# A fused mixer, attention and feed-forward layer: one exponential for key tiles 1 and 2, preloaded mixer banks, merged projections, postponed division

## The chip, the cores and the metric

The kernel runs on the 8 cores of one Trainium2 chip. Each core takes one of 8 batch elements and does the same work on it; nothing is sent between cores. The metric is device time in microseconds (us) of the slowest core. A core has TensorE (PE, matrix products into the PSUM banks), VectorE (DVE), ScalarE (ACT), GpSimd (POOL) and the queue engine SyncE (SP), which run their own instruction streams and wait for one another through counting semaphores.

## What is computed

Per batch element, a mixer over 256 image tokens of width 256 and a text branch of 77 tokens give a sequence of S = 333 rows. Causal attention with 16 heads of 16 follows, then a gated feed-forward of width 768. Cut to what matters here:

```python
# mixer (256 rows)
ew = jnp.exp(w_bias * local_mask); ek = jnp.exp(k)
num = einsum('ts,nsd->ntd', ew, ek * v); den = einsum('ts,nsd->ntd', ew, ek)
y = sigmoid(q) * num / den
h = y @ out_w + out_b + _flatten(x)            # then a norm with gain and shift
# text branch: embedding, causal convolution, softmax over 64 features -> 77 rows
# attention on _layernorm(h), 16 heads of 16, causal softmax over 333 keys
scores = einsum('bhtc,bhkc->bhtk', q, k) * 0.25
attn = softmax(where(causal, scores, -inf)); out = einsum('bhtk,bhkc->bhtc', attn, v) @ Wo.T
h = h + out
h = h + (silu(n @ Wg.T) * (n @ Wu.T)) @ Wd.T   # n = _layernorm(h)
```

## The kernel before, in words

The instruction streams of all engines are written out by hand, one block each (`block.sync`, `block.gpsimd`, `block.scalar`, `block.vector`, `block.tensor`). Within an engine the order is fixed; between engines only semaphores order the work. The PSUM memory is held as four double banks `PAIRS[0..3]` (banks 0 to 7). The 333 rows are split in `TILES` of 128, 128 and 77 rows.

**Mixer.** TensorE makes the k, v and q projections (L786, L791), then 32 instructions of weighted averages (L798: denominators of both tiles, then numerators). `input_and_bias` (L822) writes the input rows and the bias into the banks `MIXED`: a matrix product of the transposed input `xs` with `res_w`, which holds an identity and, below it, the bias. `mixer_out` (L828) adds the output projection of `yT` on top. `yT` comes from DVE's reciprocals of the denominators (L518), POOL's products with the sigmoid (`gate`, L309) and DVE's product with the numerators (`average`, L513).

**Norms.** `Norm` sums on DVE, POOL takes the inverse root (L315), and DVE applies it (L553, `att.apply`). TensorE turns each normalised tile (`columns`, L880), ACT or DVE copies it to `xlnT` (L411, L610), and TensorE projects queries and keys per tile (`first_projections`, L860). Between them stand filling products (`keep_warm`, L775) with nothing to compute.

**Attention.** The queries and keys are split in a 16-bit high half (ACT, L418) and a low half (DVE, `low_halves`, L619), and stacked so that one product in 16 bits has nearly full precision. Stacks of pairs 0, 1, 3 and 5 are made by TensorE (`stack`, L913, L915) and copied by ACT (L422, L429); those of pairs 2, 4, 6 and 7 by SP's transfers (L260). Heads are worked in eight pairs. The order is the list `UNITS`, which the blocks of PE, DVE, ACT and POOL walk alike: M (scores by query, for the row maxima; TensorE L929, DVE L631), X (turning the maxima, `maxima_to_rows`, L942), T (scores by key, L954, exponentials on ACT L458, causal zeroes on POOL L353), V (weighted values, L965), P and W (projections of the second half and of the values), Q and K (stacks), F (filling products), O (out projection, L983). In each unit a number gives the pair and f the half: f = 0 is key tile 0, f = 1 the key tiles 1 and 2. The maxima of a pair are split by three small POOL instructions (`split_max`, L337, L339, L341); after X, DVE adds them to the queries (`shift_queries`, L641). X of pair 0 writes its result into bank 6, which belongs to `PAIRS[3]`, where the second half of the query and key projections stands. So `maxima_to_rows` has, before its first instruction:

```python
if pr:
    pe.wait_ge(s["shifted"], pr)
else:
    pe.wait_ge(s["low_ready"], 4)
```

`low_ready` counts the low halves: 4 means that both of the second half of the features are done. Behind X of pair 0 on TensorE stand Q of pair 3 (which waits for the same count) and M of pair 2. On DVE, `shift_queries(0)` follows the low halves and stands before the maxima of pair 2.

After the weighted values of a group of four heads DVE turns them (`turn_values`, L649), inverts the sums (`invert_sums`, L653), multiplies (`normalise`, L660) and turns them back (L668). Then come the out projection, the third norm and the feed-forward (L1050 to L1094), which the change doesn't touch.

## Time and profile before

| | us |
|---|---|
| median of 3 runs | 76.34 (76.03 to 77.78) |
| profiled execution, whole | 77.1 |
| its span, slowest core (core 1) | 75.4 |
| spans of cores 0 to 7 | 73.9, 75.4, 74.9, 74.6, 74.2, 74.3, 73.8, 74.1 |
| granted clock of cores 0 to 7, share of full speed | 1.000, 0.977, 0.977, 0.977, 0.977, 0.999, 1.000, 0.995 |

| engine | busy us | share of the span |
|---|---|---|
| PE | 64.1 | 85% |
| DVE | 52.8 | 70% |
| POOL | 31.4 | 42% |
| ACT | 30.1 | 40% |

The profile shows one execution on its slowest core. The chain is the work that ended last, followed back from the end: at each step to what released it, or to the instruction ahead of it on its engine. An operation is told as engine, line, out<-in; `banks` is a PSUM bank. Times are from the start of the span. 1.7 us of the execution lie outside the span.

### The profile page before, as it was taken

Reading aid. Unit: us, or ns where it says so; the run is one execution under the profiler, and the core shown is the slowest. Engines: PE = TensorE matmul, PEld = TensorE weight load, DVE = VectorE, ACT = ScalarE, POOL = GpSimd, SP = SyncE. Lnnn points to the kernel's source line nnn. Section 1 sums busy time; section 2 is a strip of 40 time slices with the busy share of each in tenths; the row PEclk is TensorE's granted clock in tenths of the full one; section 3 lists DMA queues with packets and bytes.
Section 4 is the critical chain, followed back from the end, with each engine's and each line's share of the span. In section 5 each row is a group of like instructions: output and inputs, shape, how many; then the busy total and the mean of one; then the engine's idle time right before and its main releaser. Section 6 shows DMA issues by size and latency. Waiting matters only on the chain.

```text
span 75.4 us, 1624 instructions; the slowest of 8 cores (73.8 to 75.4 us)
## 1 busy us (share of the span) xinstructions
PE 64.1 (85%) x534; PEld 42.0 (56%) x534; DVE 52.8 (70%) x201; ACT 30.1 (40%) x76; POOL 31.4 (42%) x87
## 2 busy tenths in 40 slices
PE   5996999974999988998798994987999499999910
PEld 2385699952359956853253453423663286777900
DVE  4710799089872258977979999976679966955750
ACT  0432730115211442445797663678000136864300
POOL 5179724225481000330667885787203500744400
PEclk9999999999569999999999999999999999999999
DMA  0749703986598751011111100000000000000014
GB/s 2 141 110 231 242 0 86 298 322 227 88 163 175 114 117 38 11 34 34 38 42 28 34 11 0 0 9 0 4 0 0 0 9 0 0 0 0 0 43 138
DMA packets 4222, 5.26 MB, mean 70 GB/s; under 512 B 1149, under 2 KB 3158, under 8 KB 4214
## 3 DMA queue, kind: packets, MB, share of 16 engines
q1 hardware_dynamic: 3438, 3.73, 16.8%
q0 software_dynamic: 320, 1.20, 9.3%
q10 hardware_dynamic: 456, 0.23, 1.3%
q8 instruction: 4, 0.07, 0.4%
q14 instruction: 4, 0.03, 0.2%
HBM read 5.48 MB, written 0.34 MB: 77 GB/s over the span
## 4 chain that ended last, share of the span: by engine, by line
PE 45%; DVE 25%; ACT 8%; DMA 7%; issue 6%; POOL 2%; SPq 2%; DVEq 1%; ACTq 0%
DVE masked L631 12%; PE banks L1078 8%; DMA wb_sb<-in_wbt 7%; PE banks L860 5%; PE banks L798 5%; PE banks L1094 5%; PE banks L775 5%; ACT probs L458 3%; PE banks L965 3%; PE banks L822 2%; PE banks L929 2%; DVE st_f L537 2%; SPq L229 2%; ACT KS L429 1%; DVE hs L709 1%
## 5 line engine op out<-in xcount | busy, mean ns | idle before, releaser
L631 DVE CUSTOM_DVE_ANT_0 masked<-banks,causal 111x111 bf16<-111x111 f32 (+2 forms) x48 | 15.7, 382 | 1.9 <-PE banks L929 1.9
L458 ACT ACTIVATE probs<-banks 128x666 f32<-128x666 f32 (+2 forms) x24 | 11.1, 510 | 3.8 <-PE banks L954 3.8
L353 POOL TENSOR_SCALAR_AFFINE_SELECT probs<-probs 128x256 f32<-128x256 f32 (+1 forms) x24 | 8.8, 386 | 4.8 <-ACT probs L458 4.4
L775 PE MATMUL banks<-const-bfloat16-1.0 128*128 128x512 bf16 x26 | 9.8, 522 | 0.8 <-PEq L1168 0.8
L360 POOL TENSOR_TENSOR hTl<-hh,hTh 128x333 f16<-128x333 f32 x5 | 4.0, 803 | 6.4 <-ACT hTh L478 6.3
L337 POOL TENSOR_SCALAR mhl<-mx 111x6 f16<-111x6 f32 x8 | 2.1, 258 | 10.2 <-DVE mx L631 10.0
L860 PE MATMUL banks<-xlnT,wqkv_sb 128*128 128x128 f32 (+1 forms) x48 | 6.3, 281 | 0.0
L965 PE MATMUL banks<-probs,V 128*32 128x333 f32 (+2 forms) x96 | 5.8, 344 | 0.4 <-ACT probs L458 0.4
L860 PEld LDWEIGHTS banks<-xlnT,wqkv_sb 128*128 128x128 f32 x48 | 5.7, 191 | 0.7 <-ACT xlnT L411 0.5
L954 PE MATMUL banks<-QS,KS 64*128 64x333 f16 (+2 forms) x48 | 4.9, 255 | 1.3 <-DVE QS L641 0.8
L1078 PE MATMUL banks<-xfl,wgu_sb 128*128 128x333 f16 x20 | 5.8, 306 | 0.0
L1078 PE MATMUL banks<-xfh,wgu_sb 128*128 128x333 f16 x20 | 5.7, 305 | 0.0
L929 PE MATMUL banks<-KS,QS 64*111 64x111 f16 (+2 forms) x48 | 5.2, 273 | 0.5 <-ACT KS L429 0.4
L775 PEld LDWEIGHTS banks<-const-bfloat16-1.0 128*128 128x128 bf16 x26 | 3.0, 123 | 4.6 <-issue 3.7
L954 PEld LDWEIGHTS banks<-QS,KS 64*128 64x128 f16 (+1 forms) x48 | 1.9, 103 | 4.9 <-ACT probs L458 2.6
L747 DVE SCALAR_TENSOR_TENSOR ag<-tg,banks 128x333 f32<-128x333 f32 x6 | 3.0, 501 | 2.3 <-ACT tg L474 2.3
L466 ACT CAST xfh<-banks 128x256 f16<-128x256 f32 (+1 forms) x3 | 1.0, 347 | 7.7 <-PE banks L1050 7.6
L798 PEld LDWEIGHTS banks<-ew,ekv 128*128 128x128 f32 x32 | 3.6, 192 | 0.6 <-ACT ekv L374 0.6
L798 PE MATMUL banks<-ew,ekv 128*128 128x128 f32 x32 | 3.8, 278 | 0.1
L929 PEld LDWEIGHTS banks<-KS,QS 64*111 64x111 f16 x48 | 2.5, 127 | 2.4 <-ACT probs L458 0.9
L631 DVE DVE_READ_ACCUMULATOR2_ANT mx<- 111x1 f32 x48 | 3.9, 80 | 0.0
L315 POOL TENSOR_TENSOR rs_f<-ve_f,nhalf 128x1 f32<-128x1 f32 (+1 forms) x3 | 1.7, 598 | 5.1 <-DVE ve_f L547 5.1
(131 smaller groups left out, 134.4 us busy)
## 6 DMA issues: line engine op xcount, KB each, us to landing
wqkv_sb<-in_wqkv_t SPq DMA_DIRECT2D x1, 768.0 KB, 6.4
wgu_sb<-in_wgu POOLq DMA_DIRECT2D x1, 768.0 KB, 9.1
sel_sb<-in_select SPq DMA_DIRECT2D x1, 512.0 KB, 7.3
wd_sb<-in_wd POOLq DMA_DIRECT2D x1, 384.0 KB, 5.9
xs<-in_x_mix SPq DMA_DIRECT2D x2, 128.0 KB, 4.0
wb_sb<-in_wbt SPq DMA_DIRECT2D x2, 128.0 KB, 5.3
outw_sb<-in_outw SPq DMA_DIRECT2D x1, 256.0 KB, 4.8
rows_sb<-in_rows SPq DMA_DIRECT2D x1, 256.0 KB, 4.7
```

Source lines behind the costliest of these rows:

```text
L353: g.affine_select(out=blk, in_=blk, compare_op=ALU.is_ge, fill=0.0, base=0, pattern=[[0, 2], [1, rows]], channel_multiplier=-1).then_inc(s ...
L360: g.tensor_tensor(hTl[:, c, :], hh[:, c % 2, :], hTh[:, c, :], ALU.subtract).then_inc(s["h_lo"], 1)
L458: a.activation(probs[0:rows, pr, :, QOFF[kt]:QOFF[kt] + QW[kt]], pair[0:rows, :].rearrange("p (e w) -> p e w", e=2)[:, :, off:off + QW[kt] ...
L631: last = v.tensor_tensor_reduce(masked[0:QT, e, at:at + cols], pair[0:QT, 512 * e + off:512 * e + off + cols], causal[0:QT, 3 * QT - cols: ...
L775: mm(dst, ones[:, 0:P], ones, start=True, stop=True)
L798: last = mm(dst, ekv[:, kt, nd, P * c:P * c + P], ew[:, kt, P * t:P * t + P], start=(kt == 0), stop=(kt == 1))
L860: last = mm(dst[:, t0:t0 + cols], wqkv_sb[:, qk, kc, P * c:P * c + P], xlnT[:, kc, t0:t0 + cols], start=(kc == 0), stop=(kc == CH - 1))
L929: last = mm(dst[:, off:off + QT * (t + 1)], QS[r, pr, QT * t:QT * t + QT], KS[r, pr, 0:QT * (t + 1)], start=(n == 0), stop=True, skip_grou ...
L954: last = mm(pair[0:rows, off:off + QW[kt]], KS[r, pr, t0:t0 + rows], QS[r, pr, t0:S], start=(n == 0), stop=True, skip_group_check=True)
L965: last = mm(WV[g][32 * j:32 * j + 32, t0:S], V[0:rows, kt, 4 * g + j, :], probs[0:rows, 2 * g + j // 2, j % 2, QOFF[kt]:QOFF[kt] + QW[kt]] ...
L1078: last = mm(dst[:, 0:S], wgu_sb[:, gu, kc, P * c:P * c + P], x[:, kc, :], start=(kc == 0 and x is xfh), stop=(kc == CH - 1 and x is xfl))
L1094: return mm(DOWN[t][0:rows, 0:MODEL], x[:, k, t0:t0 + rows], wd_sb[:, k, :], start=(k == 0 and x is hTh), stop=(k == HC - 1 and x is hTl), ...
```

## The change

Seven things are done at once.

1. The mixer's input comes a second time as rows (`xf`, 256 KB, fifth in SP's queue) and the bias as a full tile (`outb_sb`, 128 KB in place of 64 KB). POOL adds them (`xfb`), TensorE clears the two banks with one product of ones each, ACT copies `xfb` over it, and `mixer_out` adds on top. `input_and_bias` and `res_w` go.
2. POOL's zeroing of `V` moves behind the gates, of which it keeps three; the fourth is DVE's.
3. The second norm's first tile is applied by ACT, with a bias `nmr` made by POOL.
4. `first_projections` takes tiles 1 and 2 in one go of 205 columns, once both are copied.
5. The low halves of the second half of the features are POOL's. ACT copies the two projections from PSUM (`qk_copy`) for it.
6. Scores by key of tile 2 use 128 keys, the last 51 of them zeroes in `KS`, so that one exponential covers key tiles 1 and 2.
7. The split of the last pair's maxima is DVE's, in two instructions, and the divisions of the first group of heads come after it.

```diff
 def read_out(unit):
-    return {"P": ("low_ready", 2 * pr + 2), "M": ("row_max", 2 * pr + f + 1),
+    return {"P": ("qk_copied", 2) if pr else ("low_ready", 2), "M": ("row_max", 2 * pr + f + 1),
...
             load(wb_sb[:, :, P:L], wbt[:, :, P:L], "loaded_wb_rest")
+            load(xf[:, :, :], x_rows, "loaded_xf")
             load(pos_sb[:, :], pos, "loaded_pos")
...
-            load(KS[3:P:4, 1:HPAIRS, :], key_rows, "loaded_key_rows")
+            sp.wait_ge(s["key_ends"], 1)
+            load(KS[3:P:4, 1:HPAIRS, 0:S], key_rows[:, :, 0:S], "loaded_key_rows")
...
+            pool.wait_ge(s["loaded_outb"], 16)
+            pool.wait_ge(s["loaded_xf"], 16)
+            for t in range(2):
+                g.tensor_tensor(xfb[:, t, :], xf[:, t, :], outb_sb[:, :], ALU.add).then_inc(s["xfb_ready"], 1)
...
+            for t, c in ((0, 0), (0, 1), (1, 0)):
+                gate(t, c)
+
             g.memset(V[:, :, :, :], 0.0).then_inc(s["zeros_ready"], 1)
...
-            for t in range(2):
-                for c in range(CH):
-                    gate(t, c)
...
+            inverse_root("att", 0, 1, ve_a, rs_a)
+            pool.wait_ge(s["att_rstd"], 1)
+            g.tensor_scalar(nmr[:, :], mv_a[:, 0, 0:1], rs_a[:, 0:1], -1.0, ALU.mult, ALU.mult) \
+                .then_inc(s["att_moved"], 1)
...
+            def low_halves_1():
+
+                for qk, (hi, lo) in enumerate(((q_hi, q_lo), (k_hi, k_lo))):
+                    pool.wait_ge(s["high_ready"], qk + 3)
+                    pool.wait_ge(s["qk_copied"], qk + 1)
+                    g.tensor_tensor(lo[:, 1, :], qk_copy[:, qk, :], hi[:, 1, :], ALU.subtract).then_inc(s["low_ready"], 1)
+
             for u in UNITS:
                 kind, pr, f = u
-                if kind == "M" and f == 1:
+                if kind == "M" and f == 1 and pr < HPAIRS - 1:
                     split_max(pr)
+                if u == ("M", 1, 1):
+                    low_halves_1()
...
+            for t in range(2):
+                act.wait_ge(s["xfb_ready"], t + 1)
+                act.wait_ge(s["mixed_cleared"], t + 1)
+                a.copy(MIXED[t], xfb[:, t, :]).then_inc(s["input_there"], 1)
...
+            act.wait_ge(s["att_moved"], 1)
+            act.wait_ge(s["resid_ready"], 1)
+            a.activation(xln[:, 0, :], resid[:, 0, :], ACT.Identity, bias=nmr[:, 0:1], scale=rs_a[:, 0:1]) \
+                .then_inc(s["first_applied"], 1)
...
                     a.copy(dst[:, pr, :], PAIRS[(0, 3)[pr]][:, 512 * qk:512 * qk + S]).then_inc(s["high_ready"], 1)
+                    if pr:
+                        a.copy(qk_copy[:, qk, :], PAIRS[3][:, 512 * qk:512 * qk + S]).then_inc(s["qk_copied"], 1)
...
-                    for kt in ((0,), (1, 2))[f]:
-                        rows, off = TILES[kt][1], (0, 0, QW[1])[kt]
-                        a.activation(probs[0:rows, pr, :, QOFF[kt]:QOFF[kt] + QW[kt]],
-                                     pair[0:rows, :].rearrange("p (e w) -> p e w", e=2)[:, :, off:off + QW[kt]],
-                                     ACT.Exp, scale=HD ** -0.5).then_inc(s["exp_done"], 1)
+                    cols = slice(0, S) if f == 0 else slice(S, PW)
+                    a.activation(probs[:, pr, :, cols],
+                                 pair[:, :].rearrange("p (e w) -> p e w", e=2)[:, :, 0:cols.stop - cols.start],
+                                 ACT.Exp, scale=HD ** -0.5).then_inc(s["exp_done"], 1 + f)
...
+            v.memset(KS[:, :, S:3 * P], 0.0).then_inc(s["key_ends"], 1)
...
+            v.tensor_tensor(gd[:, 1, P:2 * P], rden[:, 1, P:2 * P], sg[:, 1, P:2 * P], ALU.mult) \
+                .then_inc(s["last_gate"], 1)
...
-            att.apply(0, 1, resid[:, 0, :], xln)
...
+            def split_last_max():
+
+                pr = HPAIRS - 1
+                dve.wait_ge(s["row_max"], 2 * HPAIRS)
+                dve.wait_ge(s["mt_tr"], pr - 1)
...
+                v.tensor_scalar(hi, m, -1.0 / BIG, None, ALU.mult).then_inc(s["last_hi"], 1)
+                dve.wait_ge(s["last_hi"], 1)
+                v.scalar_tensor_tensor(out=lo, in0=hi, scalar=BIG, in1=m, op0=ALU.mult, op1=ALU.add) \
+                    .then_inc(s["maxima_ready"], 3)
...
                     row_max(u, PAIRS[place(u)])
-                    if u == ("M", 1, 1):
-                        low_halves(1)
-                    if u == ("M", 6, 0):
-                        invert_sums(0)
...
-                    elif u == ("M", 6, 1):
-                        normalise(0)
                     elif u == ("M", 7, 1):
-                        turn_values(1)
+                        split_last_max()
+                        invert_sums(0)
                 elif u == ("X", HPAIRS - 1, 0):
                     shift_queries(pr)
+                    normalise(0)
+                    turn_values(1)
...
             denominators(0)
+            pe.wait_ge(s["ekv_ready"], 2)
+            for t in range(2):
+
+                mm(MIXED[t], ones[:, 0:P], ones[:, 0:MODEL], start=True, stop=True).then_inc(s["mixed_cleared"], 1)
             denominators(1)
...
-            input_and_bias(0)
-            input_and_bias(1)
...
-                if n < 2:
-                    pe.wait_ge(s["xt_copied"], n + 1)
-                else:
+                pe.wait_ge(s["xt_copied"], n + 1)
+                if n:
                     pe.wait_ge(s["xt_copied_last"], 1)
-                last = project(PAIRS[0][:, 512 * qk:512 * qk + S], qk, 0, *TILES[n])
-                if n == 2:
+                last = project(PAIRS[0][:, 512 * qk:512 * qk + S], qk, 0, *((0, P), (P, S - P))[n])
+                if n:
...
-                        last = mm(pair[0:rows, off:off + QW[kt]], KS[r, pr, t0:t0 + rows], QS[r, pr, t0:S],
+                        last = mm(pair[:, off:off + QW[kt]], KS[r, pr, t0:t0 + P], QS[r, pr, t0:S],
```

Three places show the new order. POOL's stream between the setup and the maxima of the third pair, where the two subtractions come in; `mhl` and `mbig` are the parts of the split maxima. Before:

```order
L337 TENSOR_SCALAR mhl<-mx 111x6
L339 TENSOR_SCALAR mbig<-mhl 111x6
L341 TENSOR_TENSOR mhl<-mx,mbig 111x6
L353 AFFINE_SELECT probs<-probs 128x2x128
L337 TENSOR_SCALAR mhl<-mx 111x6
```

Now (L348, L350 and L352 are the same split, L373 the same select):

```order
L348 TENSOR_SCALAR mhl<-mx 111x6
L350 TENSOR_SCALAR mbig<-mhl 111x6
L352 TENSOR_TENSOR mhl<-mx,mbig 111x6
L359 TENSOR_TENSOR q_lo<-qk_copy,q_hi 128x333
L359 TENSOR_TENSOR k_lo<-qk_copy,k_hi 128x333
L373 AFFINE_SELECT probs<-probs 128x2x128
```

The subtractions stand behind the split of pair 1. What waits for them on TensorE is the same as before, in the changed kernel:

```order
L909 MATMUL banks<-wqkv_sb,xlnT 128x256 x4
L985 MATMUL banks<-ident_h,mhl 128x111 [waits low_ready,maxima_ready]
L985 MATMUL banks<-ident_h,mhl 128x111 x2
L956 MATMUL banks<-q_hi,sel_sb 128x333 [waits high_ready,stacked,low_ready]
L958 MATMUL banks<-q_lo,sel_sb 128x333 [waits low_ready]
```

L985 is X of pair 0, and its wait for `low_ready` is kept. TensorE's stream in the mixer, before:

```order
L798 MATMUL banks<-ew,ekv 128x128 x16
L822 MATMUL banks<-res_w,xs 128x64 x8
L839 MATMUL banks<-ident,resid 64x77
L828 MATMUL banks<-outw_sb,yT 128x256 x2
```

and now:

```order
L846 MATMUL banks<-ew,ekv 128x128 x4
L865 MATMUL banks<-const-bfloat16-1.0 128x256 x2
L846 MATMUL banks<-ew,ekv 128x128 x12
L881 MATMUL banks<-ident,resid 64x77
L874 MATMUL banks<-outw_sb,yT 128x256 x2
```

Eight products are gone ahead of the output projection, and two short ones come in among the averages. DVE's stream from the last row maxima on, before:

```order
L641 TENSOR_TENSOR QS<-QS,banks 128x333
L649 STREAM_TRANSPOSE valT<-banks 128x352
L641 TENSOR_TENSOR QS<-QS,banks 128x333
L653 RECIPROCAL denr<-valT 128x11
L660 TENSOR_TENSOR headT<-valT,denr 128x11x16
```

and now:

```order
L679 TENSOR_TENSOR QS<-QS,banks 128x333
L716 TENSOR_SCALAR mhl<-mx 111x6
L718 SCALAR_TENSOR_TENSOR mhl<-mhl,mx 111x6
L691 RECIPROCAL denr<-valT 128x11
L679 TENSOR_TENSOR QS<-QS,banks 128x333
L698 TENSOR_TENSOR headT<-valT,denr 128x11x16
L687 STREAM_TRANSPOSE valT<-banks 128x352
```

The two small instructions stand behind the shift of pair 6, and the first group's reciprocal and product have moved here from between the maxima of pairs 6 and 7.

## Rows read from the trace of the kernel before

**Rows 1.** Page of core 1, its first line: span, and the cores' range.

```profile
span 75.4 us, 1624 instructions; the slowest of 8 cores (73.8 to 75.4 us)
```

**Rows 2.** Chain of waits, core 1: start us, us, what.

```profile
8.71 3.84 PE banks L798 x32
12.55 1.73 PE banks L822 x16
23.92 2.83 PE banks L860 x24
45.41 0.14 DVE denr L653
46.58 0.25 DVE headT L660
48.77 0.26 POOL mhl L337
49.70 0.32 PE banks L942 x3
```

**Rows 3.** Timeline, DVE: start us, us, instruction, xcount [idle before, releaser].

```profile
7.51 0.94 DVE L497 TENSOR_TENSOR wbm<-wb_sb,mask_sb 128x256 f32<-128x256 f32 x2 [3.48 <-DMA wb_sb<-in_wbt]
12.03 0.40 DVE L513 TENSOR_TENSOR yT<-gd,banks 128x256 f32<-128x256 f32 x1
```

**Rows 4.** Issues to landing (page), and the issue of that load on SP's timeline.

```profile
outw_sb<-in_outw SPq DMA_DIRECT2D x1, 256.0 KB, 4.8
4.02 0.38 SPq L229 DMA_DIRECT2D outw_sb<-in_outw  x1
```

**Rows 5.** Groups by form, POOL: count | busy us, mean ns | idle before.

```profile
L360 POOL TENSOR_TENSOR hTl<-hh,hTh 128x333 f16<-128x333 f32 x5 | 4.0, 803 | 6.4 <-ACT hTh L478 6.3
L309 POOL TENSOR_TENSOR gd<-rden,sg 128x128 f32<-128x128 f32 x4 | 1.8, 454 | 3.0 <-DVE rden L518 3.0
```

**Rows 6.** Timeline, DVE, the copy of normalised tile 2.

```profile
23.96 0.32 DVE L610 COPY xlnT<-banks 128x154 f32<-128x154 f32 x1 [1.24 <-PE banks L880]
```

**Rows 7.** Timeline, POOL, the split of pair 1's maxima, first and last of three.

```profile
32.58 0.25 POOL L337 TENSOR_SCALAR mhl<-mx 111x6 f16<-111x6 f32 x1 [0.93 <-DVE mx L631]
33.24 0.21 POOL L341 TENSOR_TENSOR mhl<-mx,mbig 111x6 f16<-111x6 f32 x1
```

**Rows 8.** Timeline, PE, before and at X of pair 0.

```profile
31.30 1.99 PE L867 MATMUL banks<-wqkv_sb,xlnT 128*128 128x256 f32 x8
33.47 0.31 PE L942 MATMUL banks<-ident_h,mhl 111*128 111x111 f16 x3 [0.17 <-POOL mhl L341]
```

**Rows 9.** Groups by form, ACT: the exponentials of key tiles 0 and 1.

```profile
L458 ACT ACTIVATE probs<-banks 128x666 f32<-128x666 f32 x8 | 5.8, 726 | 2.5 <-PE banks L954 2.5
L458 ACT ACTIVATE probs<-banks 128x410 f32<-128x410 f32 x8 | 4.1, 514 | 1.2 <-PE banks L954 1.2
```

**Rows 10.** Timeline, ACT and POOL: the last pair's exponentials and selects.

```profile
51.23 1.41 ACT L458 ACTIVATE probs<-banks 128x666 f32<-128x666 f32 x3 [0.25 <-PE banks L954]
52.03 1.20 POOL L353 TENSOR_SCALAR_AFFINE_SELECT probs<-probs 128x256 f32<-128x256 f32 x3 [0.46 <-ACT probs L458]
```

**Rows 11.** Timeline: selects on POOL, and two products of two SBUF operands on DVE.

```profile
49.57 2.00 POOL L353 TENSOR_SCALAR_AFFINE_SELECT probs<-probs 128x256 f32<-128x256 f32 x5
50.55 0.40 DVE L660 TENSOR_TENSOR headT<-valT,denr 128x176 f32<-128x176 f32 x1
53.09 0.34 DVE L660 TENSOR_TENSOR headT<-valT,denr 128x176 f32<-128x176 f32 x1
```

**Rows 12.** Page of core 1: 40 slices of 1.9 us, PE busy, granted clock.

```profile
PE   5996999974999988998798994987999499999910
PEclk9999999999569999999999999999999999999999
```

**Rows 13.** Timeline, PE: the six filling products, core 1, then core 0.

```profile
18.78 2.74 PE L775 MATMUL banks<-const-bfloat16-1.0 128*128 128x512 bf16 x6
...
18.32 1.48 PE L775 MATMUL banks<-const-bfloat16-1.0 128*128 128x512 bf16 x6
```

More of the change, by code:

```diff
@@ L129, in build @@
         xs = sb("xs", [P, 2, H4, P])
-        res_w = sb("res_w", [P, H4, F])
+        xf = sb("xf", [P, 2, MODEL])
+        outb_sb = sb("outb_sb", [P, MODEL])
+        xfb = sb("xfb", [P, 2, MODEL])
         wkvq_sb = sb("wkvq_sb", [P, 3 * F])
@@ L318, in _ @@
             pool.wait_ge(s["sg_ready"], 1)
-            for t in range(2):
-                for c in range(CH):
-                    gate(t, c)
+            for t, c in ((0, 0), (0, 1), (1, 0)):
+                gate(t, c)
+            g.memset(V[:, :, :, :], 0.0).then_inc(s["zeros_ready"], 1)
+            pool.wait_ge(s["zeros_ready"], 1)
+            for b in range(2):
+                g.memset(V.rearrange("p t (c b j) w -> p t c b j w", b=2, j=4)[:, :, :, b, :, HD * (1 - b)], 1.0) \
+                    .then_inc(s["zeros_ready"], 1)
             inverse_root("mix", 0, 1, ve_m, rs_m)
@@ L440, in _ @@
             high_halves(0)
+            act.wait_ge(s["key_ends"], 1)
             act.wait_ge(s["zeros_ready"], 3)
@@ L813, in _ @@
             denominators(0)
+            pe.wait_ge(s["ekv_ready"], 2)
+            for t in range(2):
+                mm(MIXED[t], ones[:, 0:P], ones[:, 0:MODEL], start=True, stop=True).then_inc(s["mixed_cleared"], 1)
             denominators(1)
-            pe.wait_ge(s["ekv_ready"], 2)
             numerators(0)
             numerators(1)
-            def input_and_bias(t):
-                for h in range(H4):
-                    mm(MIXED[t][:, F * h:F * h + F], xs[:, t, h, :], res_w[:, h, :], start=(h == 0), stop=False,
-                       skip_group_check=True)
             def mixer_out(t):
+                pe.wait_ge(s["input_there"], t + 1)
                 pe.wait_ge(s["y_ready"], t + 1)
@@ L897, in _ @@
             columns(2)
-            for n in range(1, 3):
-                for qk in range(2):
-                    first_projections(n, qk)
+            for qk in range(2):
+                first_projections(1, qk)
             def projections(c, t):
@@ L948, in scores_by_key @@
                 pe.wait_ge(s["shifted"], pr + 1)
+                if pr == 0:
+                    pe.wait_ge(s["key_ends"], 1)
                 for n, kt in enumerate(((0,), (1, 2))[f]):
```

52 lines of the change are left out of this document (28 added, 24 removed).

## The prediction

> **What bounds the kernel now.** I read the page first, for the span of the slowest core: 75.4 us [rows 1]; the profiled execution took 77.1 us, so 1.7 us lie around the span. The median of the three runs is 76.34, 0.76 below the profiled one. The sum is made against 77.1 and its difference carried to 76.34.
>
> Then I read the chain of waits [rows 2], for who holds the end in each place the change touches. The reader is to see four owners. In the mixer it is TensorE without a gap: 32 averages (3.84 us), then the 16 instructions of `input_and_bias` (1.73 us). Around 24 us it is TensorE again, with 24 projection instructions in 2.83 us. In the attention it is DVE, and `denr` and `headT` of the first group stand in the chain (0.14 and 0.25 us). After the last row maxima it is POOL: the split begins at 48.77 and X of pair 7 starts at 49.70, 0.93 us later.
>
> Third come the timelines, around each of these places, for what comes next if the owner gets out of the way.
>
> **1. Mixer banks: -1.51 us.** Removed from the chain are 1.73 us [rows 2]. Two clearing products of 256 columns come in; six filling ones of 512 columns take 1.48 us at full clock [rows 13], about 0.22 us from one to the next, so one of half the columns is 0.11, both 0.22. TensorE would be free for `mixer_out(0)` at 12.55 + 0.22 = 12.8, where it starts after 14.28 now. Is its other input there? `yT` of tile 0 is done at 12.03 + 0.40 = 12.43 [rows 3]. The rows `xf` are issued one place ahead of `pos_sb`; the output weights, of the same 256 KB, are issued at 4.02 and take 4.8 us to land [rows 4], so `xf` should land between 8.1 and 8.8. POOL's two additions of 256 columns lie between its forms of 128 and 333 columns (454 and 803 ns) [rows 5], some 0.67 us each: done by 10.2. The copies on ACT, idle there, are done by about 11.2. All of it hides under the averages; that cover has 1.5 us in it. The zeroing of `V` and the fourth gate hide likewise, in the wait for `mixer_out(0)`.
>
> **2. More to load: +0.1 us.** The masked weights start when their transfer lands, at 7.51 after 3.48 us of idling [rows 3]. The bias tile is 64 KB larger and is in flight then, on another queue. Nothing more than nothing at one end; at the other, the rate of the output weights' load (256 KB in 4.8 us [rows 4]) would make 64 KB cost 1.2 us if nothing overlapped, but that load ran among others and is mostly latency. I take 0.1, near the lower end, because the transfers of `xf` itself stand behind the masked weights in the same queue. `key_ends` costs nothing: it falls into DVE's 3.48 us of idling.
>
> **3. Norm and merged projections: -0.1 us.** The 24 instructions in 2.83 us are 0.118 us each [rows 2]. Sixteen of them (tiles 1 and 2) take 1.89 us; the eight that replace them have 205 columns for 128 and take at most 0.118 x 205/128 = 0.189 each, 1.51 us. But tile 1 starts at 23.92 now, and the merged ones must wait for the copy of tile 2, which ends at 23.96 + 0.32 = 24.28 [rows 6]. 23.92 + 1.89 = 25.81 and 24.28 + 1.51 = 25.79: the same. DVE has one apply less in front of tiles 1 and 2, which helps only where TensorE isn't the late one; on this core it is. Bounds: 0.4 less (one apply) and 0.3 more (ACT and `nmr` in place of DVE).
>
> **4. Low halves on POOL: +1.65 us.** This is the step that decides. X of pair 0 waits for `low_ready` 4. Now TensorE comes from the value products (start 31.30, 1.99 us, so 33.29) and X starts at 33.47 [rows 8]: DVE's low halves are ready when TensorE is. In the changed kernel POOL first splits the maxima of pair 1, from 32.58 to 33.24 + 0.21 = 33.45 [rows 7], and only then subtracts twice. The same form, 128x333 in 16 bits from 32, takes 803 ns on POOL [rows 5]. 33.45 + 0.05 + 2 x 0.80 = 35.1, and X starts at 35.12 instead of 33.47. Behind it in TensorE's stream stand Q of pair 3 and M of pair 2; on DVE `shift_queries(0)` stands in front of the maxima of pair 2. So both engines stop, DVE spends waiting what it no longer subtracts, and since DVE is the chain's owner from there to 48.7, what is lost stays lost. ACT's two more copies fall where it waits for the value products. Bounds: 1.2 (if POOL is quicker than its form says) and 1.8.
>
> **5. DVE relieved, last maxima, exponentials: -0.55 us.** `denr` and `headT` leave the chain, 0.39 us. The last split: X waits 0.93 us for it now; two small instructions on DVE of about `denr`'s 0.14 us each, with a handover between, after a shift that stood there anyway, take it to some 0.5, so 0.4 less. That makes 0.8, but ACT is right behind. One exponential covers 564 elements instead of 410 and 154. From 666 in 726 ns and 410 in 514 ns [rows 9] the slope is 0.83 ns per element and the fixed part 174 ns, so the merged one takes 641 ns. Three in a row take 1.41 us now [rows 10]; two would take about 0.726 + 0.641 - 0.06 = 1.31, 0.1 less per pair. ACT's wait before the last pair is 0.25 us [rows 10], and that is all the idle time there is to take back. What ACT itself can gain at the end is 0.14 (`denr` ahead of the pairs still to come) + 0.25 + two or three times 0.1 = 0.6 to 0.7. The last select now has to wait for the longer exponential, which gives 0.1 back. I take 0.55. Mid-way the 0.1 per pair is worth nothing, because DVE covers it.
>
> **Sum.** -1.51 + 0.1 - 0.1 + 1.65 - 0.55 = -0.41 us: profiled execution 76.7, median 76.34 - 0.41 = **75.9 us**.
>
> **A rule against the change.** While POOL ran five selects without a gap (49.57 to 51.57), a DVE product of two SBUF operands took 0.40 us, against 0.34 where POOL soon goes idle [rows 11]: a neighbour costs 0.06 us. The Trainium skill, "SBUF — State Buffer", section "SBUF: two separate sides", says that VectorE and GpSimd take a shared pair of ports exclusively, so that a VectorE instruction with two SBUF inputs waits for a whole GpSimd instruction that reads SBUF, and the other way round. By that rule the trace's 0.06 is too little, and the second instruction of the new split could wait out a select.
>
> **Rivals.**
> - *The low halves cost nothing.* If the pause at X were caught up later, or were not there, step 4 falls away and the time is 75.9 - 1.65 = 74.3. For it: DVE idles now and then before 39 us. Against: each of those pauses waits for TensorE or ACT, and they are behind X too. 0.12.
> - *The pause lets TensorE's clock fall* (slower than before). TensorE would stand still from 33.3 to 35.1. On this core the page shows a slice with 0.4 busy and then two slices at 0.5 and 0.6 of the clock, that is the 1.2 GHz level [rows 12]; the six filling products took 2.74 us there and 1.48 us on core 0, 1.26 us more [rows 13]. The same at 35 us, with the stacks of pair 3 and the scores of pair 2 next in the chain, gives 75.9 + 1.3 = 77.2. It decides from a price of 0.41 us on. Against: 2 us of unbroken work stand ahead of the pause. 0.15.
> - *The input rows land late.* Beyond 10.3 us POOL's gates slip behind the additions, and `yT` follows. With 0.6 us of delay for `mixer_out(0)`: 76.5. 0.1.
> - *The clock holds on the core that now loses it*: in the text branch the fall costs up to 1.26 us [rows 13], and then other cores, now up to 1.6 us ahead of it [rows 1], end last. 75.9 - 0.8 = 75.1. 0.08.
> - *The shared ports*: one select, 0.40 us (2.00 us in five [rows 11]), in front of the last X: 76.3. 0.05.
>
> **How the numbers follow.** The forecast, 75.3 to 76.4 by the bounds of steps 2, 3 and 5, has 0.5. The range takes in late rows, the ports, the held clock and most of the fallen clock: 74.8 to 77.2. Below it is nearly all of the first rival (0.1), above it half of the second and whatever I haven't seen (0.1). A measurement of this kernel tells about 2% from no change, 1.5 us: faster is below 74.8, slower is above 77.9. Faster 0.14, the first rival and some of the fourth; slower 0.05, a clock that falls for longer; the same 0.81.
>
> **What would show it.** Step 1: `mixer_out` within 0.1 us of the last average, and everything to the filling products 1.4 to 1.5 us earlier. Step 2: the masked weights' product on the slowest core later than now, or not. Step 3: the merged products start as the copy of tile 2 ends, and the first stack starts 1.51 + 8 x 0.118 = 2.45 us later or a little less. Step 4: on TensorE an idle time of about 1.8 us in front of X of pair 0, ended by POOL's `k_lo`, and DVE idle from the last maximum of pair 1 to its shift. If that idle time is under 0.5 us, the forecast is wrong by more than 1 us. Step 5: X of pair 7 within 0.6 us of the last maximum, and ACT without a pause over the last two pairs. The second rival would show as a granted clock of 0.5 in a slice after X.

## The result

The changed kernel takes **80.02 us** (median of 4, 79.58 to 80.82) where the kernel before takes 76.65 (76.03 to 77.78): 1.045 times as long, interval 1.033 to 1.057. Slower, by 3.4 us. Forecast were 75.9 us, a range up to 77.2, and 0.05 for slower. (The 76.34 of the prediction is the median of the first three of the same four executions of before.) Medians here and below take in every timed execution, while ratios and their intervals leave out those in which the cores of one half of the chip ran over 1% longer than the other half at a lower clock, or which lay over 1.5% above the fastest.

The page after, of its slowest core, core 0 (the profiled execution took 79.86 us, span 78.1; 1.76 us lie around it):

```profile
span 78.1 us, 1596 instructions; the slowest of 8 cores (74.1 to 78.1 us)
PE   5999799757979799099999998699799499999920
POOL 3095298656600014801735288657500620573400
PEclk9999999999999999955555899999999999999998
```

These are 40 slices of 1.95 us. [Rows 12] show two slices at the lower level of TensorE's clock (1.2 GHz), around 20 us. Here there are five of them and the edge of a sixth, from 33 us on, and they are not in the text branch but in the middle of the attention. TensorE is busy there by nine tenths and more: low clock and full work at once.

The list of cores (span, mean granted clock) divides the eight:

```profile
core 0: 78.1 us, clock 0.931
core 1: 74.6 us, clock 0.994
core 2: 77.9 us, clock 0.934
core 3: 74.1 us, clock 0.993
core 4: 76.0 us, clock 0.973
core 5: 74.3 us, clock 0.994
core 6: 77.7 us, clock 0.934
core 7: 77.3 us, clock 0.952
```

Core 4 was low in the text branch, for 3.4 us, as cores of the kernel before are: that gives a mean of 0.97 to 0.98. Cores 0, 2 and 6 were low for 10.2 us after X of pair 0 and core 7 for 6.8. Cores 1, 3 and 5 kept the clock, and at 74.1 to 74.6 us they are within the range of the cores of before (73.8 to 75.4, [rows 1]). Without the four that lost the clock in the attention, core 4 would end last, at 76.0: they make 2.1 of the 2.7 us by which the slowest span has grown (75.4 to 78.1).

**The place.** X of pair 0, on TensorE, core 0 (low afterwards) and then core 3 (not), with what stands behind it:

```profile
33.21 0.44 PE L985 MATMUL banks<-ident_h,mhl 111*128 111x111 f16 x3 [1.99 <-POOL k_lo L359]
33.45 0.49 PE L956 MATMUL banks<-q_hi,sel_sb 128*128 128x333 f16 x1
34.14 0.53 PE L972 MATMUL banks<-KS,QS 64*111 64x111 f16 x4
...
32.50 0.31 PE L985 MATMUL banks<-ident_h,mhl 111*128 111x111 f16 x3 [1.99 <-POOL k_lo L359]
32.65 0.31 PE L956 MATMUL banks<-q_hi,sel_sb 128*128 128x333 f16 x1
33.03 0.36 PE L972 MATMUL banks<-KS,QS 64*111 64x111 f16 x4
```

In [rows 8] X waits 0.17 us for the split. It now waits 1.99 us for `k_lo`, on all eight cores. Both cores stand still for the same time; the three rows take 0.44 to 0.53 us on the one and 0.31 to 0.36 on the other. POOL on core 0 shows why the wait is that long, and DVE what stands behind it:

```profile
30.70 0.25 POOL L348 TENSOR_SCALAR mhl<-mx 111x6 f16<-111x6 f32 x1 [0.95 <-DVE mx L669]
31.36 0.22 POOL L352 TENSOR_TENSOR mhl<-mx,mbig 111x6 f16<-111x6 f32 x1
31.51 0.78 POOL L359 TENSOR_TENSOR q_lo<-qk_copy,q_hi 128x333 f16<-128x333 f32 x1
32.24 0.82 POOL L359 TENSOR_TENSOR k_lo<-qk_copy,k_hi 128x333 f16<-128x333 f32 x1
...
33.69 0.33 DVE L679 TENSOR_TENSOR QS<-QS,banks 128x333 f16<-128x333 f16 x1 [3.08 <-PE banks L985]
```

The split comes first and then two subtractions of about 0.80 us, as [rows 5, 7] had it. DVE stands idle for 3.08 us, and then owns the chain.

**The price.** Busy time in 10.3 us from X of pair 0 on, core 0 and then core 3 (PE, PEld, DVE, ACT, POOL, each with its instructions; granted clock; DMA):

```profile
33.21:43.51 10.30, 10.11 (x54) 3.60 (x55) 5.98 (x35) 5.04 (x11) 3.50 (x12) 0.50 0.13 32
...
32.50:42.80 10.30, 9.30 (x103) 4.12 (x103) 9.07 (x53) 7.22 (x14) 5.62 (x19) 1.00 0.12 32
```

On core 3 DVE and TensorE are both nearly full, and 103 products get through. On core 0 TensorE is full with 54, and DVE falls from 9.07 to 5.98 us of work: TensorE has become the bound. From X of pair 0 to X of pair 7 core 3 takes 15.85 us (32.50 to 48.35) and core 0 takes 19.21 (33.21 to 52.42): **3.36 us for 10.2 us of low clock**, 0.33 us per us. Core 2 took 19.11 us with 10.2 low, core 6 18.86, and core 7 18.08 with 6.8: 0.29 to 0.33 per us. The filling products of [rows 13] lost 1.26 us in a low stretch of 3.4 us, 0.37 per us. Not all of that reached the end: from the text's transpose to the first scores by query, core 1 of before took 13.95 us and core 0 13.05, so that low stretch cost 0.9 us, 0.26 per us. The forecast's price thus had about the right rate and a third of the length.

The Trainium skill, "TensorE: Matmul & The Clock Gate", section "HAM oscillation — how this bites in real kernels", reckons the penalty as the throttled time multiplied by one half. By that the price would be an estimated 5.1 us. The measurement decides: 3.36, as the end was DVE's at full clock, with TensorE busy 9.30 of 10.30 us, so that part of TensorE's slowing fell into its own room.

### The profile page after: what moved, and what is told of

The parts are those of the page before. It is cut to its first block, busy times and chain, and to the rows that moved or that the text cites. A ratio compares the mean times of both kernels' runs of the same rounds, so it can differ in the third digit from the quotient of the medians.

```text
span 78.1 us, 1596 instructions; the slowest of 8 cores (74.1 to 78.1 us)
## 1 busy us (share of the span) xinstructions
PE 65.3 (84%) x512; PEld 40.7 (52%) x512; DVE 52.7 (68%) x202; ACT 31.8 (41%) x73; POOL 32.9 (42%) x86
## 4 chain that ended last, share of the span: by engine, by line
PE 33%; DVE 16%; ACT 4%; POOL 3%; issue 3%; DVEq 0%; ACTq 0%; POOLq 0%
PE banks L1123 7%; DVE masked L669 7%; PE banks L999 5%; PE banks L1139 4%; PE banks L1010 4%; ACT probs L490 3%; PE banks L909 3%; PE banks L972 2%; PE banks L985 2%; DVE st_f L576 2%; PE banks L956 2%; DVE hs L757 1%; PE banks L1104 1%; PE banks L958 1%; DVE valT L687 1%
## 5 line engine op out<-in xcount | busy, mean ns | idle before, releaser
L490 ACT ACTIVATE probs<-banks 128x666 f32<-128x666 f32 (+1 forms) x16 | 10.8, 682 | 4.9 <-PE banks L999 4.8
L373 POOL TENSOR_SCALAR_AFFINE_SELECT probs<-probs 128x256 f32<-128x256 f32 (+1 forms) x24 | 8.9, 390 | 8.6 <-ACT probs L490 8.4
L823 PE MATMUL banks<-const-bfloat16-1.0 128*128 128x512 bf16 x26 | 8.3, 457 | 0.8 <-PEq L1214 0.8
L972 PE MATMUL banks<-KS,QS 64*111 64x111 f16 (+2 forms) x48 | 6.3, 322 | 0.5 <-ACT KS L461 0.4
L999 PE MATMUL banks<-QS,KS 64*128 64x333 f16 (+2 forms) x48 | 5.6, 287 | 1.1 <-ACT probs L490 0.9
L902 PE MATMUL banks<-xlnT,wqkv_sb 128*128 128x128 f32 (+2 forms) x40 | 5.8, 293 | 0.5 <-DVE xlnT L648 0.5
L348 POOL TENSOR_SCALAR mhl<-mx 111x6 f16<-111x6 f32 x7 | 1.8, 258 | 10.3 <-DVE mx L669 10.3
L679 DVE TENSOR_TENSOR QS<-QS,banks 128x333 f16<-128x333 f16 x8 | 2.6, 328 | 3.7 <-PE banks L985 3.7
L999 PEld LDWEIGHTS banks<-QS,KS 64*128 64x128 f16 x48 | 1.8, 97 | 5.7 <-issue 2.5
L985 PE MATMUL banks<-ident_h,mhl 111*128 111x111 f16 x24 | 3.0, 243 | 2.1 <-POOL k_lo L359 2.0
L909 PE MATMUL banks<-wqkv_sb,xlnT 128*128 128x256 f32 (+1 forms) x12 | 4.3, 485 | 0.0
L985 PEld LDWEIGHTS banks<-ident_h,mhl 111*128 111x128 f16 x24 | 1.6, 107 | 5.1 <-issue 3.9
```

The costliest lines, as they stand in the source:

```text
L373: g.affine_select(out=blk, in_=blk, compare_op=ALU.is_ge, fill=0.0, base=0, pattern=[[0, 2], [1, rows]], channel_multiplier=-1).then_inc(s ...
L490: a.activation(probs[:, pr, :, cols], pair[:, :].rearrange("p (e w) -> p e w", e=2)[:, :, 0:cols.stop - cols.start], ACT.Exp, scale=HD ** ...
L823: mm(dst, ones[:, 0:P], ones, start=True, stop=True)
L902: last = mm(dst[:, t0:t0 + cols], wqkv_sb[:, qk, kc, P * c:P * c + P], xlnT[:, kc, t0:t0 + cols], start=(kc == 0), stop=(kc == CH - 1))
L909: last = mm(dst[0:rows, :], xlnT[:, kc, t0:t0 + rows], wqkv_sb[:, 2, kc, :], start=(kc == 0), stop=(kc == CH - 1), skip_group_check=True)
L972: last = mm(dst[:, off:off + QT * (t + 1)], QS[r, pr, QT * t:QT * t + QT], KS[r, pr, 0:QT * (t + 1)], start=(n == 0), stop=True, skip_grou ...
```

## Experiments

Two figures are read from every kernel. One is the ratio of its time to the kernel before. The other uses the spans and mean clocks of all eight cores in every execution: the mean span of **undisturbed cores** (mean clock over 0.99), which is good to 0.1 or 0.2 us (one kernel, timed in two sets, came out 1.38 and 1.24 under before), and the count of **cores that fell** (mean clock under 0.96, that is some 6 us at the lower level). The kernels were timed in sets, each together with the kernel before, and a kernel is compared with the before of its own set. Undisturbed cores of the kernel before take 74.0 to 74.3 us, by set; 8 of its 464 core-executions fell. Those of the change take 74.7, and 20 of 40 fell. The list of cores of before in the change's own set is on record for one execution only, so the 74.7 is 0.4 to 0.7 us more than before, by set.

### Is it the pause? (e1_relaxed, r1_relaxed_again, e2_filled)

X doesn't read `k_lo`. It waits for `low_ready` 4 because that frees the bank that Q and K of pairs 4 to 7 lay in. With ScalarE's copies in place, these free the bank:

```diff
-                    pe.wait_ge(s["low_ready"], 4)      # at X(0), and at pair 3's stacks
+                    pe.wait_ge(s["qk_copied"], 2)
```

> The changed kernel, but X of pair 0 and the stacks of pair 3 wait for ACT's second copy of the projections (`qk_copied` 2) instead of POOL's low halves. Everything else as in the change. Theory A (the pause in front of X of pair 0, 2.0 us on TensorE, lets the clock fall to the 1.2 GHz level on most cores, and that low level is what costs): the pause is gone, no core falls to the low level between 30 and 45 us, and with the other edits' gain the time is 75.0, 0.97 to 0.99 of the kernel before. Theory B (the input rows and the bias tile make the masked weights late, and the clock falls for that): still 78 or more. Theory C (the two copies and the longer exponential slow ACT and with it the attention): still over 77, with ACT in the chain.

Measured: 75.48 us, ratio 0.983 (0.970 to 0.996). Theory A; B and C fall. Again, in another set:

> The same kernel as e1_relaxed, again, for a narrower interval and beside the three others of this call: the earlier ratio was 0.983 (0.970 to 0.996), and the three kernels that put one part back came 0.2, 0.4, 1.0 and 1.5 us above it. Theory A: 0.980 to 0.986, no core with a low clock in the attention, pause of TensorE before the first scores of pair 2's tile 0 at 0.2 us.

Measured: 75.91 us, ratio 0.986 (0.980 to 0.991). In both together no core in 80 fell; undisturbed cores are 1.3 us below those of before. X there, core 0 of the second, with no idle time in front that the view shows:

```profile
29.12 2.00 PE L909 MATMUL banks<-wqkv_sb,xlnT 128*128 128x256 f32 x8
30.96 0.31 PE L985 MATMUL banks<-ident_h,mhl 111*128 111x111 f16 x3
```

The same subtractions begin 0.45 us after X, and nobody waits:

```profile
31.41 0.78 POOL L359 TENSOR_TENSOR q_lo<-qk_copy,q_hi 128x333 f16<-128x333 f32 x1
32.14 0.82 POOL L359 TENSOR_TENSOR k_lo<-qk_copy,k_hi 128x333 f16<-128x333 f32 x1
```

This version is faster than both kernels. Against before the gain is some 1.5%, under the 2% from which two kernels are called different here, but both intervals lie below 1. The second kernel keeps the wait and fills it with eight products into a free bank:

```diff
+                    if pr == 0:
+                        pe.wait_ge(s["qk_copied"], 2)
+                        keep_warm(bank[6], 8)
                     pe.wait_ge(s["low_ready"], 4)
```

> The changed kernel with eight filling products of 512 columns (about 1.75 us) into bank 6 in front of X of pair 0, once both copies of the projections are made. The pause stays for everything that waits for X; only TensorE is not idle in it. Theory A: the clock holds from 30 to 45 us on all cores that held it before 30 us, and the time is that of the change less the low level: 76.2 to 77.0. If the work lost is the pause itself and not the clock: 79 to 80.

Measured: 77.5 us, ratio 1.011 (1.006 to 1.016), none of 80 fell. Theory A, though 0.5 us above its 77.0. X waits as long as ever, but TensorE idles 0.24 us of it:

```profile
32.91 0.31 PE L985 MATMUL banks<-ident_h,mhl 111*128 111x111 f16 x3 [0.24 <-POOL k_lo L359]
```

This splits the loss into two. Undisturbed cores: 2.0 us above the relaxed kernel, which is the stop itself. Change against filled: 1.045 - 1.011 = 0.034, **2.6 us, which is the clock alone**, give or take 1 us by the two intervals. The stop had been forecast (1.65), a bit small; the clock came on top.

### The edit by itself, and without it (e3_lows_only, e4_lows_on_dve)

The kernel before with nothing but the low halves on POOL (and the wait for the bank's reading that goes with ACT's copies, `read_out`):

```diff
                     if pr:
+                        a.copy(qk_copy[:, qk, :], PAIRS[3][:, 512 * qk:512 * qk + S]).then_inc(s["qk_copied"], 1)
...
+                if u == ("M", 1, 1):
+                    low_halves_1()                    # on POOL; DVE's low_halves(1) goes
```

> The kernel before with one edit alone: the low halves of the second half on POOL behind the split of pair 1, with ACT's two copies. Theory A: X of pair 0 starts 1.65 us later, the clock falls on several cores as in the change and stays low some 10 us, 1.65 + 3.5 = about 5 us more than before on the slowest core, 80 to 82. Theory B: 1.65 us more and no fall, 78.3.

Measured: 81.06 us (79.42 to 82.89), beside 76.8 for before. There is no ratio for it. X waits 1.80 us there, on core 1; undisturbed cores take 1.6 us more than before, and 14 of 32 fell: theory A.

```profile
34.16 0.31 PE L952 MATMUL banks<-ident_h,mhl 111*128 111x111 f16 x3 [1.80 <-POOL k_lo L349]
```

So this one edit makes the whole loss and more (4.3 us against 3.4, by medians); the others give back. The change with the low halves on DVE again:

> The changed kernel with one edit undone: DVE makes the low halves of the second half from PSUM, as before, and ACT makes no copies. Theory A: no pause on TensorE, no fall at 33 us; against before -1.51 (mixer) + 0.6 (later masked weights) - 0.3 (end of the attention) = about -1.2, 75.3. Theory B: 78 or more.

Measured: 76.68 us (75.58 to 78.43), with no ratio here either. That is over theory A's 75.3, but what A says of the pause and of the clock holds. Undisturbed cores 1.0 us below before; 0 of 32 fell; idle time in front of X 0.37 us. The relaxed kernel is 0.3 us below it: that is what POOL's help is worth when nobody waits for it.

### How long a pause? (h1_half_pause, h2_longer_pause, i3_half_filled)

X after `q_lo` and the copies only (`low_ready` 3); and the change with a third subtraction of the same size, into a spare tile, ahead of the two:

> The change, with tile 0 of pair 2 waiting for the first of POOL's two subtractions only (and for ScalarE's copies), so that TensorE pauses some 1.2 us where the change pauses 2.0 and the relaxed one 0.2. Theory A (the length of the pause decides, and 1.2 us is short enough): no core at the low clock, the relaxed time plus 1.0 us, 76.5 us. Rival B (any pause over a few tenths lets the clock fall on some cores): two or more cores at a mean clock under 0.95 with spans over 76 us, and 78 us or more.

> The change, with a third POOL subtraction into a tile that nobody reads ahead of the two, so that TensorE pauses some 2.8 us, not 2.0. Theory A (the length of the pause decides how many cores fall; four did at 2.0 us): six or more cores under 0.95, the slowest near 79 us, 81 us. Rival B (which cores fall is set by where the pause lies in time on each core, not by its length): again about four, and 80.8 us (the pause's 0.8 us alone). Rival C (the low clock lasts longer after a longer pause): the low stretch is over 10.2 us on the slowest core, over 82 us.

Measured: 78.92 us, ratio 1.019 (1.011 to 1.026), and 82.31 us, ratio 1.063 (1.055 to 1.071). With half the pause theory A falls: 10 of 56 cores fell, where it had none, and the time is over B's 78, though two or more cores fell in only three of the seven executions. With the longer pause theory A's count holds (six to eight cores in each execution), and so does C's length (13.7 us low on the slowest core, over 82 us); B falls. The pauses, with the duration of X's three products behind them, on core 0 of each:

```profile
31.61 0.31 PE L986 MATMUL banks<-ident_h,mhl 111*128 111x111 f16 x3 [1.21 <-POOL q_lo L359]
...
34.26 0.44 PE L988 MATMUL banks<-ident_h,mhl 111*128 111x111 f16 x3 [2.69 <-POOL k_lo L362]
```

Then the change with four filling products, not eight, so that TensorE idles 1.11 us while X waits its full time:

> The change, with four filling products at the start of TensorE's pause, so that it idles some 1.1 us of the 2.0. Theory A (TensorE's own idle time decides, not how long useful work stops): as in the half pause, where one core in six fell low, and the pause's 2 us stay: some 78 us, with 5 to 15 of 40 cores under a mean clock of 0.96. Rival B (the 2 us without scores decide): half of the cores under 0.96 as in the change, 80 us.

Measured: 78.98 us, ratio 1.019 (1.011 to 1.028); 3 of 48 fell. By the count theory A holds, with even fewer than it said; the time lies between its 78 and B's 80.

| TensorE idle before X, us | kernels | cores that fell | low after X in the profile |
| --- | --- | --- | --- |
| 0 to 0.4 | relaxed (both), filled, on DVE | 0 of 192 | none |
| 1.1 to 1.2 | half pause, half filled | 13 of 104 (10 of 56, 3 of 48) | none of 16 |
| 1.8 | low halves only | 14 of 32 | 4 of 8, 6.8 to 10.2 us |
| 2.0 | the change | 20 of 40 | 4 of 8, 6.8 to 10.2 us |
| 2.7 | longer pause | 55 of 64 | 8 of 8, 6.8 to 13.7 us |

The background is not nought: 8 of 464 fell in the kernel before, and 5 of 448 in the seven kernels of the next section, which have the relaxed wait. The longer TensorE stands idle, the more cores lose the clock. Which ones changes from execution to execution, and what picks them these runs don't show. Half filled, whose useful work stops as long as the change's, stands with the half pause and below: TensorE's own idle time decides, not how long the scores stop. With 13.7 us low, the core of the longer pause takes 20.08 us from X(0) to X(7), 4.2 more than the 15.85 above: 0.31 us per us again. In the half pause undisturbed cores are 1.6 us above the relaxed kernel for 1.0 us of pause. Of the other 0.6, 0.1 lies between X(0) and X(7) (16.07 us for 15.96); where the rest went isn't known.

### The other steps, one at a time from the relaxed kernel (g1 to g4, h3, i1, i2)

Each has one part of the change put back as it was before, except h3.

> Base: e1_relaxed, the change with the two waits on the last low half taken off tile 0 of pair 2 and off pair 3's stacks (75.48 us, fast runs 75.0). This kernel puts back only the input rows and bias as eight products with res_w, in place of the two full tiles, POOL's additions and ScalarE's copies. Theory A (the steps of the prediction are terms of a sum that stand by themselves: the eight products cost the 1.51 us that they took before, and what the two full tiles add to the DMA queues is 0.4 us, as the weights' landings in the traces of before and after differ): 1.1 us above e1_relaxed, 76.6 us. Rival B (the two full tiles cost next to nothing, 0.1 us, as predicted): 1.4 us above, 76.9. Rival C (the products lie in a place that the wait for the input's gates covers now): within 0.3 us of e1_relaxed.

Measured: 77.03 us, ratio 1.003 (1.000 to 1.007). Undisturbed cores 1.2 us above the relaxed kernel, between theories A and B. The first averages start at 8.43 us on the mean of the eight cores; the three other kernels of that set start them at 8.83 to 9.00.

> Base: the relaxed kernel. The 256 KB of input rows are loaded behind the output weights, not ahead of positions and output weights. Theory A (those rows push the masked weights' and each other's landing back, and the first averages wait for the masked weights): the averages start as early as in the kernel before (8.5 us) or up to 0.4 us earlier than in the relaxed one, the copies of the rows into the mixer banks are still there in time: 0.2 to 0.5 us below the relaxed kernel. Rival B (all the queue's loads are in flight together, so that the order hardly matters): within 0.15 us. Rival C (the rows now land after 9 us and the mixer's products wait for them): 0.3 us or more above.

The edit moves one load:

```diff
-            load(xf[:, :, :], x_rows, "loaded_xf")
             load(pos_sb[:, :], pos, "loaded_pos")
             load(outw_sb[:, :, :], outw, "loaded_outw")
+            load(xf[:, :, :], x_rows, "loaded_xf")
```

Measured: 76.15 us, ratio 0.986 (0.980 to 0.991); undisturbed cores 0.4 us above the relaxed kernel. The averages started no earlier (9.04 us on the mean, 8.78 in the relaxed one), and POOL got the rows later, core 0 of relaxed and then of this one:

```profile
9.05 1.41 POOL L305 TENSOR_TENSOR xfb<-xf,outb_sb 128x256 f32<-128x256 f32 x2 [1.87 <-DMA xf<-in_x_rows]
...
10.36 1.41 POOL L305 TENSOR_TENSOR xfb<-xf,outb_sb 128x256 f32<-128x256 f32 x2 [3.22 <-DMA xf<-in_x_rows]
```

Theory A falls: the rows' place isn't what delays the masked weights. The time is rival C's, but its wait is only part of it: on core 0 `mixer_out(0)` starts 0.20 us behind the text's transpose, where it is 0.07 in the relaxed kernel, and the averages' later start makes more.

> Base: e1_relaxed. This kernel puts back only the end of the attention's vector work: the last split of the maxima on POOL, and the divisions of tile 0 ahead of the last unit, not behind the last maxima. Theory A (the end of the attention hangs on the last maxima, so the split on VectorE and the postponed division bring the 0.55 us that was predicted, less the 0.3 us that the traces do not show): 0.2 to 0.6 us above e1_relaxed, 75.9 us. Rival B (the end hangs on the value products and the exponentials): within 0.15 us of e1_relaxed.

Measured: 76.9 us, ratio 0.997 (0.992 to 1.001); undisturbed cores 0.4 us above. Theory A.

> Base: e1_relaxed. This kernel puts back only the separate exponentials of key tiles 1 and 2 (two ScalarE instructions for the one over padded keys). Theory A (ScalarE is not what sets the end of the attention, except at the last pair, where one fixed cost of some 0.2 us is saved): 0.1 to 0.2 us above e1_relaxed. Rival B (ScalarE paces the last units, so each of the eight saved instructions counts in part): 0.5 us or more above.

Measured: 76.09 us, ratio 0.989 (0.984 to 0.993); undisturbed cores level with the relaxed kernel's two sets (-1.30 against before, relaxed -1.24 and -1.38). That is a little under theory A's gain, and B falls. The merged exponential, the headline of the change, is worth nothing that can be seen.

> Base: e1_relaxed. This kernel puts back only the apply of the norm's first token tile on VectorE (0.41 us in the trace of before; ScalarE's takes 0.60 in that of after, and POOL's product stands ahead of it); the merged projections stay. Theory A (the first transposes wait for that apply and the longer ScalarE instruction eats what freeing VectorE gives): within 0.2 us of e1_relaxed, either side. Rival B (freeing VectorE brings the other two tiles earlier and the projections start on the last of these): 0.3 to 0.5 us above e1_relaxed.

Measured: 75.84 us, ratio 0.985 (0.981 to 0.990). The stretch from the text's transpose to the first scores by query is 13.36 us on undisturbed cores, as in the relaxed kernel (13.37): theory A. Undisturbed spans are 0.2 to 0.35 us above the relaxed kernel's, but they also hold the start of the averages, which came later here (9.00 us on the mean, against 8.38 and 8.78). So the stretch, which agrees to 0.02 us from core to core where nothing disturbs it, is the better measure for step 3.

> Base: the relaxed kernel. All of the prediction's step 3 is put back: the first token tile's norm applied on VectorE, and the first projections in three token tiles. On undisturbed cores the stretch from the text's transpose to the first scores by query takes 13.05 us in the kernel before and 13.36 in the relaxed one. Theory A (step 3 costs 0.3 us, the longer ScalarE apply and the merged projections' later start both): 13.05 us there again, spans 0.3 us below the relaxed kernel's, 75.6 us. Rival B (the apply alone costs 0.5 us and the merged projections give 0.2 back): 13.05 here too, and then 13.6 with the projections alone put back. Rival C (step 3 is even): within 0.1 us of the relaxed kernel.

Measured: 76.03 us, ratio 0.982 (0.973 to 0.992), the lowest undisturbed cores of all, 1.6 us below before; the stretch is 13.06 us, as theory A and rival B both said.

> Base: the relaxed kernel. Only the first projections are back in three token tiles; ScalarE still applies the first tile's norm. Theory A (merged projections wait for the last tile's copy, which costs what their fewer products save): within 0.1 us of the relaxed kernel. Rival B (merged projections save 0.2 us): 0.2 us above. Rival C (merged projections cost 0.3 us, since tile 1's products lay in the wait for the last copy): 0.3 us below.

Measured: 75.91 us, ratio 0.989 (0.982 to 0.995); the stretch is 13.18 us. Undisturbed spans are level with the relaxed kernel's (-1.33), with the averages starting at 8.96 us. So by the stretch merged projections lose 0.2 us, rival C nearly; with them back, ScalarE's apply loses 0.1 more. TensorE in the relaxed kernel, and then with all of step 3 back:

```profile
21.26 0.30 PE L925 MATMUL banks<-ident,xln 77*128 77x77 f32 x2
22.06 2.52 PE L902 MATMUL banks<-xlnT,wqkv_sb 128*128 128x205 f32 x16 [0.50 <-DVE xlnT L648]
24.41 0.30 PE L956 MATMUL banks<-q_hi,sel_sb 128*128 128x333 f16 x1
...
21.75 0.35 PE L915 MATMUL banks<-ident,xln 77*128 77x77 f32 x2
21.94 2.89 PE L895 MATMUL banks<-xlnT,wqkv_sb 128*128 128x128 f32 x24
24.66 0.30 PE L948 MATMUL banks<-q_hi,sel_sb 128*128 128x333 f16 x1
```

From the last transposes to the first stack: 3.15 us merged, 2.91 in three tiles. The eight products of tile 1 used to fill the 0.5 us in which tile 2's copy was made.

## Why the prediction was wrong

**Step 4 and its second rival decided.** The working of the step held: split first, then two subtractions, X behind them, 1.8 us more idle time in front of X than before (1.65 was taken, 1.8 was its upper bound), and DVE as the owner behind. What failed is what was made of that pause:

- *The price.* 1.3 us was taken from six filling products in the text branch. The runs showed 2.6 us at the median (change against filled) and 3.36 on the slowest core. The rate per us of low clock was about right (0.37 taken, 0.29 to 0.33 measured); the length was taken over from another place, 3.4 us, where it is 6.8 to 10.2 in the change and up to 13.7 after the longer pause. The filling products told how much a low stretch costs, not how long it lasts.
- *The chance.* 0.15, "against: 2 us of unbroken work stand ahead of the pause". That work did not prevent it: half of all core-executions fell, and a time that is the slowest of eight cores needs only one. All five executions of the change had three or more. [Rows 12, 13] had the evidence: the kernel before lost the clock on part of its cores at its slackest place, and step 4 made a longer stop than any in that kernel (the longest was 1.1 us, ahead of the feed-forward, and the clock held there). With what the runs now show, the rival as the forecast gives 75.9 + 2.6 = 78.5, and with the sum's own error below, 79.4; the last 0.6 us to 80.02 is within the 1 us on the 2.6.

**The sum before the clock** was -0.41; undisturbed cores of the change came out at +0.4 to +0.7 against those of before. By steps:

1. *Mixer banks*, -1.51: right. From the first average to the text's transpose 5.41 us became 3.89 (core 3: 8.04 to 11.93), and `mixer_out(0)` starts 0.07 us behind. Input rows and copies were hidden, though the load took 5.8 us where 4.8 was assumed.
2. *More to load*, +0.1: too small, 0.3 by g1 (1.51 - 1.2). In the profiled change the second half of the masked weights starts on core 0 at 8.54, 1.45 us after the first, where [rows 3] have both in one piece of 0.94 us. Which load does it is open: moving the rows didn't cure it, and in the set of e1 to e4 the kernels with full tiles start their averages no later than the one without (8.26 to 8.56 us on the mean of eight cores, against 8.47).
3. *Norm and projections*, -0.1: wrong in sign, +0.3 (i1). Merged products take 0.37 us less (22.06 to 24.41 against 21.94 to 24.66), as reckoned (1.89 + 0.94 less 0.94 + 1.51: 0.38). But their start comes 0.80 us after that of tile 2's transposes, and the products of three tiles came after 0.19: 0.61 us of waiting where the sum had 0.36 (23.92 to 24.28). Of the rest, 0.15 is the handover from the copy's end to TensorE.
4. *Low halves*, +1.65: 1.8 to 2.0.
5. *DVE relieved*, -0.55: about half of it. X(0) to X(7) went from 16.23 to 15.85 us, so -0.38, and about 0.1 is given back after that (the last values are turned 0.26 us earlier, counted from X(0)). The split does what was said: 0.17 and 0.18 us on DVE (core 3), ready at 47.97, 0.62 us after the last maximum. But TensorE is held until 48.10 by ACT's exponential, and X starts at 48.35, 1.0 us after that maximum, not within 0.6: ACT was as close behind as the step said, and took back more. The exponentials' share is nil.

Step by step that is -1.5 + 0.3 + 0.3 + 1.9 - 0.3 = +0.7, at the upper end of what was measured.

*The other rivals.* The low halves cost nothing: false as the kernel stands, true as soon as the wait is relaxed. The late rows didn't happen in the change. The clock did hold in the text branch on seven of the eight cores of the profiled change (core 4 lost it), and that counts for nothing beside the fall in the attention. The shared ports: on core 3 a DVE product of two SBUF operands lay wholly inside POOL's four selects (49.25 to 51.09) and took 0.34 us, beginning 0.03 us after the reciprocal ahead of it; one at 48.95, most of which ran beside an idle POOL, took 0.33. By the rule of the Trainium skill ("SBUF — State Buffer", section "SBUF: two separate sides") it should have waited for a running select, of at most 0.45 us each on this core; here it didn't. A second such product, beside two more selects, took 0.49: some cost, and less than a select.

```profile
49.25 1.84 POOL L373 TENSOR_SCALAR_AFFINE_SELECT probs<-probs 128x256 f32<-128x256 f32 x4 [0.44 <-ACT probs L490]
50.04 0.34 DVE L698 TENSOR_TENSOR headT<-valT,denr 128x176 f32<-128x176 f32 x1
51.74 0.49 DVE L698 TENSOR_TENSOR headT<-valT,denr 128x176 f32<-128x176 f32 x1
```

## What to carry to other kernels

A wait is often written for one reason (here: the bank is free) and satisfied by another event that used to come at the same time (here: the low halves). Before work moves to a slower engine, ask of each wait on it what it needs, and let it wait for that; here this turned +4.5% into -1.5%. And a new pause of TensorE is to be priced twice: its own length, plus the rate per us of low clock multiplied by low stretches as long as the traces of such a pause show, on the slowest of all cores.

## Not expected of the hardware

- After a pause of 2.0 or 2.7 us TensorE stayed at 1.2 GHz for 6.8, 10.2 or 13.7 us. In the low stretch of core 0 of the change it was busy 10.11 of 10.30 us. Low stretches in the text branch lasted 3.4 us. What sets the length isn't settled by these runs.
- The clock can fall after the pause is over: on core 7 of the change TensorE worked from 33.30 to 35.60 us at full clock (busy 1.96 of 2.30 us) and from 35.70 to 42.40 at half of it.
- Work of 2 us without a gap in front of the pause is no protection, and cores with the same pause at nearly the same time part ways: half fell after 2.0 us.
